# An edge sort spread in steps over both sweeps of the mixer

## The chip, the cores and the metric

The kernel runs on one core of one Trainium2 chip. The metric is the time of one execution on the device in microseconds (us). The kernel before took 2594.06 us (median of three runs, 2592.14 to 2597.83). Engines are named as the profile names them: PE is TensorE (PEld its weight loads), DVE is VectorE, ACT is ScalarE, POOL is GpSimd, SP is SyncE; a "q" behind a name (ACTq, SPq) is the part of that engine that issues instructions and DMAs.

## The reference

The kernel computes one layer of a graph network on 6250 nodes of 256 features, in fp32. Cut to what matters:

```python
xn = layernorm(x)                                     # 6250 x 256
msgs = edge_weight[:, None] * xn[dst]                 # 100,000 edges
g = segment_sum(msgs, src, 6250)                      # graph part

h0 = layernorm(xn) * ln1_w + ln1_b                    # mixer
m = (h0 @ Wx.T + bx) in 8 heads of 32
q = softmax(m @ Wq.T, over the 32);  k = softmax(m @ Wk.T, over the nodes);  v = m @ Wv.T
h = (q @ (k.T @ v)) @ Wo.T + bo + xn
mix = gelu(layernorm(h) @ W1.T + b1) @ W2.T + b2 + h  # hidden width 1024

x = x + g + mix
x = x + experts(layernorm(x))                         # 8 experts of three layers, mixed by a softmax
```

`k.T @ v` runs over all nodes, so the mixer needs two sweeps over them: sweep A makes the normalised rows `xn`, the middle values `m` and the sum `k.T @ v`; sweep B makes queries, attention output and the hidden layer. The graph part needs its edges grouped by the 128-row block of their source node.

## The kernel before, in words

The nodes are 13 chunks of 512 rows (the last is short, 106 rows). The kernel has four stages.

**Edge stage.** Each of the 128 partitions holds 782 edges. DVE and ACT count the edges per block (L1068, L458). Then each partition sorts its 929 places (edges and fillers) by key in a sorting network of 55 steps (`NET`). A step on DVE is five instructions: compare, minimum, maximum (L1137 to L1139) and two predicated copies that swap the weights (L1142, L1143). Beside it ACT copies what the step leaves in place: up to three copies of keys and one of all weights, 128x929 (all L462). Keys, weights and comparison bits each have two buffers, and a step reads one and writes the other. The predicated copies of a step wait until ACT has copied the weights of that step (`wts_moved`), and ACT's copy of weights waits for the step before (`wts_placed`). POOL meanwhile adds up the place of each unit of four edges (L330 and L336, 50 of each). After the last step ACT writes the sorted units (`units_ready`), DVE makes their addresses (`adr_ready`), and POOL scatters the units to a table in HBM with 233 indirect DMAs (L345). SP reads the table back into `recs` (L411).

**Sweep A**, 13 chunks. Per chunk DVE takes the maximum of keys (L1198), copies the values (L1205), makes the statistics and normalisation of the chunk after next twice (L1167, L1171, L1175, L1177) with a square root on ACT between (L495), and adds to the sum (L1211 to L1214, `kv_added`), for which PE's value matmuls of the next chunk (L770) wait. ACT evacuates PE's results from PSUM, takes exponentials and issues the DMAs.

**Sweep B**, 13 chunks. PE makes the hidden layer (L839) and the way down (L847) of chunk i and, between them, the attention part of chunk i + 1 (L807, L814, L821, L829). DVE does the softmax of the queries (L1255 to L1260), the residual and statistics (L1265, L1167 to L1177) and the output rows (L1276, L1278). ACT does the GELUs (L590) and evacuations. After chunk 8 DVE decodes the table to row numbers and gather indices (`decode`, L1289 to L1291), and POOL gathers the first 16 tiles of 128 rows (L362) into a ring of 16. The weights of the experts are loaded in six DMAs (L632), one a chunk, from chunk 4 on.

**Stage C**, 13 chunks: per chunk PE multiplies gathered tiles with selection matrices (L892), which DVE makes (L1328), and runs the experts. Its first chunk begins only after sweep B.

Each engine runs its own program in order; semaphores order the engines against each other. DVE and ACT run sweeps A and B in hardware loops of two chunks, with a few chunks written out at the ends.

Of the kernel before, what the change touches and what calls it, by code (L numbers as in the profile page):

```python
# [55 lines left out]
DECODE_AT = 8  # L56
# [12 lines left out]
LOAD_FROM = 4  # L69
assert GT == UNIT and LIVE <= LIST and LOADS == FULL - 2 - LOAD_FROM  # L70


def build(nc, x, src, dst, edge_weight, ln1_w, ln1_b, wx_t, bx, wq_t, wk_t, wv_t, wo_t, bo, ln2_w, ln2_b,
          w1_t, b1, w2_t, b2, wr, br, ew, eb1, eg1, ebe1, em1, ev1, eb2, eg2, ebe2, em2, ev2, ebo, out):
    with ExitStack() as ctx:
# [48 lines left out]
        with ExitStack() as early:  # L124
# [10 lines left out]
            units = eb("units", [P, UNITS, 2, UNIT])  # L135
# [14 lines left out]
            adr, row_i = eb("adr", [P, UNITS], I32), eb("row_i", [P, UNITS], I32)  # L150
        ew_l = sb("ew_l", [P, EW, D])
# [119 lines left out]
        def norm_ahead(eng, first, step):  # L271

            first()
            with eng.Fori(0, A_LOOPED) as it:
                for b in (0, 1):
                    step(it * 2 + b, b, it, CT, True, True)
            for i in range(2 * A_LOOPED, CHUNKS):
                step(i, i % 2, i // 2, CT if i < FULL else TAIL_T, i + 1 < CHUNKS, i + 2 < CHUNKS)
# [153 lines left out]
        def _(act):  # L432
# [31 lines left out]
            act.wait_ge(list_ready, 1)  # L464
            for s_, (p, k) in enumerate(NET):
                now, then = keys[s_ % 2], keys[1 - s_ % 2]
                act.wait_ge(order_known, s_)
                act.wait_ge(keys_placed, 2 * s_)
                act.wait_ge(keys_moved, s_)
                if k < p:  # L470
                    n_ = -(-LIVE // (2 * p))
                    copy(then[:, 0:k], now[:, 0:k])
                    if n_ > 1:
                        runs = [t[:, 2 * p - k:n_ * 2 * p - k].rearrange("q (b c) -> q b c", c=2 * p)[:, :, 0:2 * k] for t in (then, now)]
                        copy(*runs)
                    copy(then[:, n_ * 2 * p - k:n_ * 2 * p], now[:, n_ * 2 * p - k:n_ * 2 * p]).then_inc(keys_moved, 1)
                else:
                    act.sem_inc(keys_moved, 1)
                act.wait_ge(wts_placed, 2 * s_)
                copy(wts[1 - s_ % 2][:, 0:LIVE], wts[s_ % 2][:, 0:LIVE]).then_inc(wts_moved, 1)  # L480
            end = len(NET) % 2
            act.wait_ge(keys_placed, 2 * len(NET))
            act.wait_ge(keys_moved, len(NET))
            act.wait_ge(wts_placed, 2 * len(NET))
            for q, t in enumerate((keys[end], wts[end])):
                copy(units[:, :, q, :], t[:, 0:UNITS * UNIT].rearrange("p (g u) -> p g u", u=UNIT)).then_inc(units_ready, 1)
# [6 lines left out]
            def norm(i, b, k):  # L493
                act.wait_ge(ax_stats, 2 * i + k + 1)
                nc.scalar.activation(sd[:, :], mv[:, :, 1], ACT.Sqrt, bias=eps_ln[:, 0:1]).then_inc(ax_sd, 1)  # L495
                if k == 0:
                    act.wait_ge(axn, i + 1)
                    act.dma_start(x_rows(xn_rows, i), xa_n[b][:, :, :]).then_inc(axn_stored[b], 16)
# [18 lines left out]
            def a_first():  # L517
                norm(0, 0, 0)
                norm(0, 0, 1)
# [3 lines left out]
                norm(1, 1, 0)  # L523
                norm(1, 1, 1)

            def a_step(i, b, it, nt, more, norms):
                w = CW if nt == CT else TAIL_ROWS
                if norms and not (isinstance(i, int) and i + 3 >= CHUNKS):
# [11 lines left out]
                nc.scalar.activation(ek[:, 0:nt, :], rows(4, nt), ACT.Copy).then_inc(ek_ready, 1)  # L540
                if norms:
# [3 lines left out]
                if norms:  # L545
                    norm(i + 2, b, 1)

            norm_ahead(act, a_first, a_step)
# [62 lines left out]
            def b_step(i, b, it, mid=True):  # L611
# [17 lines left out]
            def load_experts(part):  # L629

                c = EW // LOADS
                act.dma_start(ew_l[:, bass.ds(part * c, c), :],  # L632
                              ew[bass.ds(part * (c * P), c * P), :].rearrange("(c p) h -> p c h", p=P)).then_inc(ew_loaded, 16)

            b_first()
            with act.Fori(0, LOAD_FROM // 2) as it:
                for b in (0, 1):
                    b_step(it * 2 + b, b, it)
            for half in (0, 1):
                act.wait_ge(scattered[half], SCATTERED[half])  # L640
            with act.Fori(LOAD_FROM // 2, FULL // 2 - 1) as it:
                for b in (0, 1):
                    load_experts(it * 2 + b - LOAD_FROM)
                    b_step(it * 2 + b, b, it)
            for i in (FULL - 2, FULL - 1):
                b_step(i, i % 2, i // 2, mid=i + 2 < CHUNKS)
            b_last(FULL, 0, FULL // 2)
# [7 lines left out]
            for c in range(0, EW, 2):  # L655
                nc.scalar.activation(ew_h[:, c:c + 2, :], ew_l[:, c:c + 2, :], ACT.Copy).then_inc(ew_high, 1)
# [74 lines left out]
        def _(pe):  # L731
# [180 lines left out]
            def parts(layer_, e, k):  # L912
                c = (layer_ * EXP + e) * KF + k
                return ew_h[:, c, :], ew_l[:, c, :].bitcast(F32R)
# [96 lines left out]
        def _(v):  # L1011
# [41 lines left out]
            v.sem_inc(kv_added, 1)  # L1053
# [11 lines left out]
            for k in range(1, TILES - ACT_COUNTS):  # L1065
                if k >= 3:
# [40 lines left out]
                                           op0=ALU.mult, op1=ALU.add))  # L1107
            step_on(V.tensor_tensor(shift[:, 0:TILES], base[:, 0:TILES], unit_x[:, 0:TILES], ALU.subtract))
# [19 lines left out]
            v.wait_ge(list_ready, 1)  # L1128
            for s_, (p, k) in enumerate(NET):
                low, high = pairs(keys[s_ % 2], p, k)  # L1130
                to_low, to_high = pairs(keys[1 - s_ % 2], p, k)
                w_low, w_high = pairs(wts[s_ % 2], p, k)
                w_to_low, w_to_high = pairs(wts[1 - s_ % 2], p, k)
                swap = as_pairs(swaps[s_ % 2], p, k)
                v.wait_ge(keys_placed, 2 * s_)
                v.wait_ge(keys_moved, s_)
                V.tensor_tensor(swap, low, high, ALU.is_gt).then_inc(order_known, 1)  # L1137
                V.tensor_tensor(to_low, low, high, ALU.min).then_inc(keys_placed, 1)
                V.tensor_tensor(to_high, low, high, ALU.max).then_inc(keys_placed, 1)  # L1139
                v.wait_ge(order_known, s_ + 1)  # L1140
                v.wait_ge(wts_moved, s_ + 1)
                V.copy_predicated(w_to_low, swap, w_high).then_inc(wts_placed, 1)  # L1142
                V.copy_predicated(w_to_high, swap, w_low).then_inc(wts_placed, 1)  # L1143

            v.wait_ge(step_added, TILES + 1)
            step_on(V.tensor_copy(place_i[:, :], place[:, :]))
            step_on(V.tensor_scalar(row_i[:, :], place_i[:, :], 7, None, ALU.arith_shift_right))
            V.tensor_copy(row_f[:, :], row_i[:, :])
# [342 lines left out]
```

## Time and profile before

| | us |
|---|---|
| median of three runs | 2594.06 |
| the profiled execution, its own time | 2590.68 |
| span of its trace | 2588.8 |
| edge stage, sort alone | 37.9 to 229.0 |
| sweep A | 235.4 to 428.8 |
| sweep B | 428.8 to about 981 |
| stage C | about 981 to 2588.8 |

Over the span PE is busy 82%, DVE 53%, ACT 40%, POOL 54%. "Idle before" in square brackets behind an instruction is how long its engine stood still before it, and the arrow names what ended that. PEclk is the granted TensorE clock as a share of full speed (2.4 GHz): 0.50 means the lower level, 1.2 GHz. Busy shares over the whole span say little here, since every stage has another engine that sets its pace.

### The profile page before, as it was taken

The page shows a single profiled execution, that of the slowest core. Times are in us where ns is not written, and L with a number is a line of the kernel's source. Part 1 is how long each engine was busy: PE and PEld are TensorE (multiplying, and loading weights), DVE is VectorE, ACT ScalarE, POOL GpSimd, SP SyncE. Part 2 cuts the span into 40 slices and gives each one's busy share as a digit, 9 for nine tenths or more (in the row PEclk, how much of TensorE's full clock was granted, in tenths as well). Part 3 has the DMA queues.
Part 4 walks back from the last instruction along what each step waited for, and adds up shares of the span by engine and source line. Part 5 has one row for each costly group of instructions (what it writes and reads, how often), then busy time and mean ns, then how long its engine had stood idle before and what let it go on. Part 6 is the DMA issues. An engine that isn't in the chain of part 4 may idle for free.

```text
span 2588.8 us, 37451 instructions
## 1 busy us (share of the span) xinstructions
PE 2130.3 (82%) x10197; PEld 1612.4 (62%) x10198; DVE 1368.6 (53%) x3284; ACT 1042.2 (40%) x1622; POOL 1391.3 (54%) x1356
## 2 busy tenths in 40 slices
PE   0001886899999996599989999899999999999998
PEld 0000554566666664477777777787777777777777
DVE  9997774223233233355555555455555555555555
ACT  5433654242332422144343434343534444443446
POOL 4994777710002005665757575757575756666550
PEclk9999998899999997799999999999999999999999
DMA  3001342122122203333333332333333323333360
GB/s 106 0 0 34 109 125 77 31 85 64 66 97 81 81 25 92 94 95 90 104 86 102 92 103 84 102 90 102 86 103 91 102 85 96 94 86 102 93 68 11
DMA packets 138294, 209.41 MB, mean 81 GB/s; under 512 B 47548, under 2 KB 101168, under 8 KB 138032
## 3 DMA queue, kind: packets, MB, share of 16 engines
q0 software_dynamic: 55840, 133.15, 19.5%
q10 hardware_dynamic: 57228, 66.83, 8.0%
q1 hardware_dynamic: 25092, 7.73, 1.3%
q8 instruction: 73, 1.20, 0.2%
q14 instruction: 61, 0.50, 0.1%
HBM read 177.88 MB, written 29.21 MB: 80 GB/s over the span
## 4 chain that ended last, share of the span: by engine, by line
PE 55%; DVE 15%; issue 10%; ACT 8%; POOL 7%; DMA 3%; DVEq 1%; ACTq 1%; POOLq 0%; SPq 0%
PE ps L892 14%; POOL ring L362 7%; PE ps L847 7%; PE ps L839 7%; PE ps L922 4%; PE ps L924 3%; PE ps L923 3%; ACT h_h L667 3%; DMA ring<-xn_rows,gather_idx 2%; PE ps L948 2%; PE ps L821 2%; PE ps L949 2%; PE ps L950 2%; DVE wts L1142 2%; ACT whole L666 2%
## 5 line engine op out<-in xcount | busy, mean ns | idle before, releaser
L362 POOL DMA_INDIRECT ring<-xn_rows,gather_idx x1008 | 1000.0, 992 | 979.0 <-PE ps L892 408.1
L666 ACT ACTIVATE whole<-ps,bn_t,bn_s 128x512 f32<-128x512 f32 (+1 forms) x416 | 319.9, 769 | 810.5 <-PE ps L924 690.6
L892 PE MATMUL ps<-ring,select 128*128 x2000 | 505.6, 404 | 115.2 <-SPq L421 60.9
L892 PEld LDWEIGHTS ps<-ring,select 128*128 128x128 f32 x2000 | 372.2, 197 | 230.2 <-issue 177.2
L1328 DVE TENSOR_SCALAR select<-iota,row_of,recs 128x128 f32<-128x128 f32 x1000 | 300.3, 358 | 246.9 <-PE ps L892 172.7
L1374 DVE TENSOR_TENSOR h_l<-whole,h_h 128x512 fp32r<-128x512 f32 (+1 forms) x416 | 272.1, 672 | 203.2 <-ACT h_h L667 202.5
L667 ACT ACTIVATE h_h<-ps,bn_t,bn_s 128x512 fp32r<-128x512 f32 (+1 forms) x416 | 317.3, 763 | 0.0
L345 POOL DMA_INDIRECT edge_table<-units,adr x233 | 225.2, 967 | 102.9 <-issue 77.0
L1367 DVE SCALAR_TENSOR_TENSOR x<-ps,rt,x 128x256 f32<-128x256 f32 x392 | 163.2, 477 | 161.0 <-PE ps L950 161.0
L948 PE MATMUL ps<-ew_h,h_h 128*128 128x256 f32 x784 | 231.5, 295 | 4.6 <-DVE x L1367 4.6
L949 PE MATMUL ps<-ew_l,h_h 128*128 128x256 f32 x784 | 220.6, 281 | 0.0
L950 PE MATMUL ps<-ew_h,h_l 128*128 128x256 f32 x784 | 220.2, 281 | 0.0
L746 PE MATMUL ps<-ident,hn 128*128 128x128 f32 x104 | 14.9, 292 | 211.0 <-DVE hn L1177 211.0
L847 PE MATMUL ps<-w_s,gT 128*128 128x256 f32 x784 | 181.1, 384 | 0.5 <-ACT gT L590 0.5
L839 PE MATMUL ps<-yT,w_s 128*128 128x512 f32 (+1 forms) x416 | 176.2, 577 | 2.8 <-ACT yT L583 1.5
L922 PE MATMUL ps<-h_h,ew_h 128*128 128x512 f32 (+1 forms) x416 | 169.7, 408 | 1.3 <-ACT h_h L667 1.3
L922 PE MATMUL ps<-x2T_h,ew_h 128*128 128x512 f32 (+1 forms) x416 | 165.0, 397 | 1.1 <-ACT h_h L667 1.1
L847 PEld LDWEIGHTS ps<-w_s,gT 128*128 128x128 f32 x784 | 145.3, 190 | 27.8 <-issue 8.0
L923 PE MATMUL ps<-x2T_l,ew_h 128*128 128x512 f32 (+1 forms) x416 | 162.0, 389 | 0.0
L924 PE MATMUL ps<-x2T_h,ew_l 128*128 128x512 f32 (+1 forms) x416 | 162.0, 389 | 0.0
L924 PE MATMUL ps<-h_h,ew_l 128*128 128x512 f32 (+1 forms) x416 | 160.9, 387 | 0.0
L923 PE MATMUL ps<-h_l,ew_h 128*128 128x512 f32 (+1 forms) x416 | 160.7, 386 | 0.0
(217 smaller groups left out, 3063.2 us busy)
## 6 DMA issues: line engine op xcount, KB each, us to landing
ring<-xn_rows,gather_idx POOLq DMA_INDIRECT x1008
xa<-in_x ACTq DMA_DIRECT2D x26, 512.0 KB, 3.6
xn_rows<-xa_n ACTq DMA_DIRECT2D x13, 512.0 KB, 3.0
xmid<-xmT ACTq DMA_DIRECT2D x13, 512.0 KB, 3.0
xmT<-xmid ACTq DMA_DIRECT2D x13, 512.0 KB, 5.9
xa_n<-xn_rows ACTq DMA_DIRECT2D x13, 512.0 KB, 6.4
cx<-xm_rows ACTq DMA_DIRECT2D x13, 512.0 KB, 4.8
xm_rows<-xa ACTq DMA_DIRECT2D x12, 512.0 KB, 3.4
```

What stands on the lines that cost most here:

```text
L362: pool.indirect_dma_start(ring[:, j, :], None, xn_rows, bass.IndirectOffsetOnAxis(ap=gather_idx[:, half, j % HALF:j % HALF + 1], axis=0),) ...
L666: nc.scalar.activation(whole[:, half, 0:w], src_, func, **k)
L667: nc.scalar.activation(high, src_, func, **k).then_inc(high_ready, 1)
L839: ins = mm(ps[:, 4 + m % 4, 0:w], w1_s[:, k, m * P:(m + 1) * P], yT[b][:, k, 0:w], start=k == 0, stop=k == KF - 1)
L847: mm(tile(6, j), gT[:, m, j * P:(j + 1) * P], w2_s[:, m, :], start=m == 0, stop=False)
L892: mm(ps[:, 6, 0:D], select[:, t, :], ring[:, bass.ds((q % (RING // GT)) * GT + t, 1), :], start=False, stop=False).then_inc(tiles_used, 1)
L922: mm(o, wh[:, c], xh, start=k == 0, stop=False)
L923: mm(o, wh[:, c], xl, start=False, stop=False)
L924: ins = mm(o, wl[:, c], xh, start=False, stop=k == KF - 1)
L948: mm(o, xh, wh, start=k == 0, stop=False)
L949: mm(o, xh, wl, start=False, stop=False)
L1328: V.tensor_scalar(select[:, t, :], iota[:, :], row_of[:, bass.ds(q * GT + t, 1)], recs[:, bass.ds(q, 1), 1, t], ALU.is_equal, ALU.mult).th ...
```

## The change

- The 55 steps of the sort are given out over the sweeps. Sweep A takes 2 in each even chunk and 3 in each odd one (`SORT_A`, 32 together); sweep B takes 5 in each of its first five chunks (`SORT_B`; the fifth has the last 3).
- In sweep A a step stands behind each of the two statistics of a chunk, while DVE would wait for the square root, and the third ahead of `add_kv`. In sweep B one step stands in the softmax while ACT takes the exponentials, three behind the softmax, one between the two additions of the output rows. ACT's copies are put at matching places of its program, one step ahead of DVE's in sweep B.
- The addresses and the scatter follow the fifth chunk of sweep B. The decode of the table, with it the first gathers, follows the end of sweep B. The experts' weights are loaded from chunk 6 on.
- ACT and DVE programs of both sweeps are straight code (no hardware loops); PE's stay loops.
- `kv_added` is first raised when PSUM banks 6 and 7 have been read for the counts. The store of `xn` in sweep A stands behind the evacuation of the middle values on ACT.
- `units` and `adr` lie where the experts' weights don't reach; the weights are loaded to `ew_in`, and `ew_l` is a second name for the same memory.

```diff
+LOAD_FROM = 6
+SORT_A = [2 + i % 2 for i in range(CHUNKS)]
+SORT_B = 5
+SORT_B_END = -(-(len(NET) - sum(SORT_A)) // SORT_B)
...
# ACT, sweep A
                 nc.scalar.activation(ek[:, 0:nt, :], rows(4, nt), ACT.Copy).then_inc(ek_ready, 1)
+                sort_copies(1)
                 if norms:
                     norm(i + 2, b, 0)
                 if more:
                     mid_evac(i + 1, 1 - b, it + b)
                 if norms:
+                    store_n(i + 2, b)
+                sort_copies(1)
+                if norms:
                     norm(i + 2, b, 1)
+                sort_copies(SORT_A[i] - 2)
...
# ACT, sweep B
                 q_exps(i + 1, 1 - b)
+                sorting = i < SORT_B_END
+                if sorting:
+                    sort_copies(1)
                 gelus(i, CW, HM // 2, HM)
                 q_evac(i + 1, 1 - b)
+                if sorting:
+                    sort_copies(3)
                 y_sqrt(i + 1, 1 - b)
                 y_evac(i + 1, 1 - b)
+                if i + 1 < SORT_B_END:
+                    sort_copies(1)
+                elif sorting:
+                    sorted_units()
                 store_xm(i, b, CT)
...
# DVE, sweep A
                 row_stats(xa[b], CT, stats, mv, ax_stats)
+                sort_steps(sort)
                 v.wait_ge(ax_sd, 2 * i + 1)
...
                 row_stats(xa_n[b], CT, stats, mv, ax_stats)
+                sort_steps(sort)
                 v.wait_ge(ax_sd, 2 * i + 2)
...
                 if norms:
-                    norm(i + 2, b, it + 1)
+                    norm(i + 2, b, it + 1, sort=1)
                     v.wait_ge(hn_T, i + 2)
                     norm_end(i + 2, b)
+                else:
+                    sort_steps(2)
+                sort_steps(SORT_A[i] - 2)
                 add_kv(i, b)
...
# DVE, sweep B
+            for i in range(FULL):
+                sorting = i < SORT_B_END
+                b_next(i + 1, 1 - i % 2, sorting)
+                mixed(i, i % 2, CT, sort=1 if sorting else 0)
+                if i == SORT_B_END - 1:
+                    assert sorted_[0] == len(NET)
+                    addresses()
             mixed(FULL, 0, TAIL_T)
...
             v.sem_inc(mix_done, 2)
+            v.wait_ge(head_loaded, 16)
+            decode(0, HEAD_T)
+            v.wait_ge(table_loaded, 16)
+            decode(HEAD_T, TT)
```

On DVE in one written-out chunk of sweep A, from the copy of values to the maximum of keys of the next chunk, before:

```order
L1205 COPY gT<-ps 128x1024
L1167 BN_STATS stats<-xa 128x6 x4
L1171 BN_AGGR mv<-stats 128x2 x4
L1175 RECIPROCAL rstd<-sd 128x4
L1177 TENSOR_SCALAR xa_n<-xa,mv,rstd 128x256 x4
L1167 BN_STATS stats<-xa_n 128x6 x4
L1171 BN_AGGR mv<-stats 128x2 x4
L1175 RECIPROCAL rstd<-sd 128x4
L1177 TENSOR_SCALAR hn<-xa_n,mv,rstd 128x256 x4
L1211 TENSOR_TENSOR ksum<-ksum,kscale 128x2
```

The same place on DVE now, in an early chunk, up to the second statistics:

```order
L1250 COPY gT<-ps 128x1024
L1210 BN_STATS stats<-xa 128x6 x4
L1214 BN_AGGR mv<-stats 128x2 x4
L1178 TENSOR_TENSOR swaps<-keys 128x233
L1179 TENSOR_TENSOR keys<-keys 128x233
L1180 TENSOR_TENSOR keys<-keys 128x233
L1183 COPY_PREDICATED wts<-swaps,wts 128x233
L1184 COPY_PREDICATED wts<-swaps,wts 128x233
L1218 RECIPROCAL rstd<-sd 128x4
L1220 TENSOR_SCALAR xa_n<-xa,mv,rstd 128x256 x4
L1210 BN_STATS stats<-xa_n 128x6 x4
L1214 BN_AGGR mv<-stats 128x2 x4
```

Five instructions of a sort step stand between the statistics and the reciprocal that needs the square root; the same five follow the second statistics, and in odd chunks once more ahead of the sum.

On ACT in sweep B, from the load of `x` to the square root, before:

```order
L564 DMA xa<-in_x 128x4x256
L568 ACT_TABLE_LOAD
L568 ACTIVATE qx<-qx 128x1024
L590 ACT_TABLE_LOAD
L590 ACTIVATE gT<-ps,b_s 128x512 x4
L573 ACTIVATE hT<-ps 128x512 x2
L578 ACT_TABLE_LOAD
L578 ACTIVATE sd<-mv,eps_ln 128x4
```

The same place on ACT now, in the first chunk, up to the first of the three steps behind the evacuation of the turned queries (`hT`):

```order
L596 ACTIVATE qx<-qx 128x1024
L472 ACTIVATE keys<-keys 128x4
L472 ACTIVATE keys<-keys 128x3x8
L472 ACTIVATE keys<-keys 128x4
L472 ACTIVATE wts<-wts 128x929
L618 ACT_TABLE_LOAD
L618 ACTIVATE gT<-ps,b_s 128x512 x4
L601 ACTIVATE hT<-ps 128x512 x2
L472 ACTIVATE keys<-keys 128x2
L472 ACTIVATE keys<-keys 128x3x4
L472 ACTIVATE keys<-keys 128x2
L472 ACTIVATE wts<-wts 128x929
```

The copies of one sort step stand ahead of the last four GELUs of a chunk, and those of three ahead of the square root.

## Rows read from the trace of the kernel before

**Rows 1.** Stretches: us, busy PE, PEld, DVE, ACT, POOL (instructions), PEclk, DMA share, GB/s.

```profile
37.94:229.02 191.08, 0.00 (x0) 0.00 (x0) 191.06 (x276) 76.68 (x180) 163.12 (x100) 1.00 0.00 0
259.86:413.57 153.71, 126.75 (x644) 83.44 (x644) 111.22 (x375) 90.93 (x155) 115.57 (x121) 0.98 0.36 112
471.69:968.35 496.66, 496.66 (x1920) 318.47 (x1921) 147.61 (x257) 170.34 (x216) 59.23 (x62) 1.00 0.22 69
981.20:1076.30 95.10, 57.63 (x168) 40.71 (x168) 36.16 (x101) 13.86 (x25) 67.00 (x70) 0.73 0.36 100
```

**Rows 2.** Timeline, DVE at the start: start us, duration us, engine, line, operation [idle].

```profile
233.05 0.25 DVE L1158 RECIPROCAL bn_w<-bn_w 128x16 f32<-128x16 f32 x1 [2.13 <-ACT bn_w L490]
235.40 1.41 DVE L1167 BATCH_NORM_STATS2 stats<-xa 128x6 f32<-128x256 f32 x4
```

**Rows 3.** Timeline, DVE, first instruction of some sort steps (148.19 is the 33rd step).

```profile
148.19 0.64 DVE L1137 TENSOR_TENSOR swaps<-keys 128x480 uint8<-128x480 f32 x1
...
173.85 0.61 DVE L1137 TENSOR_TENSOR swaps<-keys 128x448 uint8<-128x448 f32 x1
177.19 0.64 DVE L1137 TENSOR_TENSOR swaps<-keys 128x480 uint8<-128x480 f32 x1
...
206.57 0.61 DVE L1137 TENSOR_TENSOR swaps<-keys 128x448 uint8<-128x448 f32 x1
209.25 0.64 DVE L1137 TENSOR_TENSOR swaps<-keys 128x480 uint8<-128x480 f32 x1
```

**Rows 4.** Timeline of one chunk of sweep A, DVE and PE.

```profile
334.86 3.70 PE L753 MATMUL ps<-hT,wx_s 128*128 128x512 f32 x8 [0.27 <-ACT hT L503]
...
337.37 0.18 DVE L1175 RECIPROCAL rstd<-sd 128x4 f32<-128x4 f32 x1 [1.80 <-ACT sd L495]
...
340.57 0.38 DVE L1171 BATCH_NORM_AGGREGATE mv<-stats 128x2 f32<-128x6 f32 x4
...
340.85 1.98 PE L765 MATMUL ps<-xmT,bdkv 128*128 128x512 f32 x4 [0.50 <-ACT xmT L511]
...
341.76 0.18 DVE L1175 RECIPROCAL rstd<-sd 128x4 f32<-128x4 f32 x1 [0.81 <-ACT sd L495]
...
344.25 2.05 PE L770 MATMUL ps<-bdkv,xmT 128*128 128x128 f32 x16 [1.42 <-DVE gT L1214]
```

**Rows 5.** Timeline, PE behind longer idle times, in three stages.

```profile
247.03 5.25 PE L753 MATMUL ps<-hT,wx_s 128*128 128x512 f32 x8 [1.54 <-ACT hT L503]
...
436.69 3.75 PE L807 MATMUL ps<-bdq,xmT 128*128 128x128 f32 x16 [4.04 <-issue]
...
1015.71 3.77 PE L892 MATMUL ps<-ring,select 128*128 x8 [3.03 <-SPq L421]
```

**Rows 6.** Timeline of one chunk of sweep B, DVE and ACT.

```profile
568.06 1.22 DVE L1258 TENSOR_REDUCE qsum<-qx 128x32 f32<-128x1024 f32 x1 [4.04 <-ACT qx L568]
...
571.84 0.69 ACT L590 ACTIVATE gT<-ps,b_s 128x512 f32<-128x512 f32 x1 [0.66 <-PE ps L839]
...
583.80 1.22 DVE L1265 TENSOR_TENSOR h_mix<-ps,xa_n 128x1024 f32<-128x1024 f32 x1 [12.87 <-PE ps L822]
```

**Rows 7.** Timeline, the scatter, the table and the first gathers; the output of chunk 7.

```profile
232.11 1.24 POOL L345 DMA_INDIRECT edge_table<-units,adr  x1 [25.89 <-ACT units L462]
...
523.83 0.96 POOL L345 DMA_INDIRECT edge_table<-units,adr  x1 [5.18 <-issue]
...
536.65 0.80 SPq L411 DMA_DIRECT2D recs<-edge_table  x2
...
803.60 1.22 DVE L1278 TENSOR_TENSOR xa<-xa,ps 128x1024 f32<-128x1024 f32 x1 [7.24 <-PE ps L848]
...
813.21 0.99 POOL L362 DMA_INDIRECT ring<-xn_rows,gather_idx  x1 [278.89 <-DMA gather_idx<-idx]
...
988.28 0.95 POOL L362 DMA_INDIRECT ring<-xn_rows,gather_idx  x1 [155.31 <-PE ps L892]
```

**Rows 8.** DMA issues: KB each, median us to landing.

```profile
recs<-edge_table SPq DMA_DIRECT2D x1, 1312.0 KB, 6.0
```

More of the change, by code:

```diff
@@ L277, in norm_ahead, with a_straight @@
             for i in range(2 * A_LOOPED, CHUNKS):
+                step(i, i % 2, i // 2, CT if i < FULL else TAIL_T, i + 1 < CHUNKS, i + 2 < CHUNKS)
+        def a_straight(first, step):
+            first()
+            for i in range(CHUNKS):
                 step(i, i % 2, i // 2, CT if i < FULL else TAIL_T, i + 1 < CHUNKS, i + 2 < CHUNKS)
@@ L462, in copy @@
                 return nc.scalar.activation(to, of, ACT.Copy)
[L464 to L486, printed above, removed]
+            moved = [0]
+            def sort_copies(count):
+                for s_ in range(moved[0], min(moved[0] + count, len(NET))):
+                    p, k = NET[s_]
+                    now, then = keys[s_ % 2], keys[1 - s_ % 2]
+                    act.wait_ge(list_ready, 1)
+                    act.wait_ge(order_known, s_)
+                    act.wait_ge(keys_placed, 2 * s_)
+                    act.wait_ge(keys_moved, s_)
+                    if k < p:
+                        n_ = -(-LIVE // (2 * p))
+                        copy(then[:, 0:k], now[:, 0:k])
+                        if n_ > 1:
+                            runs = [t[:, 2 * p - k:n_ * 2 * p - k].rearrange("q (b c) -> q b c", c=2 * p)[:, :, 0:2 * k] for t in (then, now)]
+                            copy(*runs)
+                        copy(then[:, n_ * 2 * p - k:n_ * 2 * p], now[:, n_ * 2 * p - k:n_ * 2 * p]).then_inc(keys_moved, 1)
+                    else:
+                        act.sem_inc(keys_moved, 1)
+                    act.wait_ge(wts_placed, 2 * s_)
+                    copy(wts[1 - s_ % 2][:, 0:LIVE], wts[s_ % 2][:, 0:LIVE]).then_inc(wts_moved, 1)
+                    moved[0] += 1
@@ L487, in _, with sorted_units @@
+            def sorted_units():
+                end = len(NET) % 2
+                act.wait_ge(keys_placed, 2 * len(NET))
+                act.wait_ge(keys_moved, len(NET))
+                act.wait_ge(wts_placed, 2 * len(NET))
+                for q, t in enumerate((keys[end], wts[end])):
+                    copy(units[:, :, q, :], t[:, 0:UNITS * UNIT].rearrange("p (g u) -> p g u", u=UNIT)).then_inc(units_ready, 1)
             act.wait_ge(params, 16 * N_PARAMS)
@@ L527, in a_step @@
                 w = CW if nt == CT else TAIL_ROWS
-                if norms and not (isinstance(i, int) and i + 3 >= CHUNKS):
+                if norms and i + 3 < CHUNKS:
                     act.dma_start(xa[1 - b][:, :, :], x_rows(x, i + 3)).then_inc(ax[1 - b], 16)
```

144 lines of the change are left out of this document (66 added, 78 removed).

## The prediction

> **What bounds the kernel now.** I read the stretches by stage first. In the sort (191.08 us) DVE is busy all the time and PE not at all; in sweep A PE is busy 126.75 of 153.71 us over eleven chunks and DVE 111.22; in sweep B PE is busy without a gap; in the first chunk of stage C PE is busy 57.63 of 95.10 us, and POOL's 70 gathers (one per 1.25 us) fill 88 of them [rows 1]. So the sort is bound by DVE, sweep B by PE, the start of stage C by POOL. The timeline then says what bounds sweep A: a chunk takes 153.71 / 11 = 13.97 us, DVE's only waits in it are 1.80 and 0.81 us for ACT's square roots and a short one for values, and PE's value matmuls wait 1.42 us for DVE's sum [rows 4]. It is a loop through DVE with little slack.
>
> **1. The front.** The sort no longer stands ahead of sweep A. DVE reaches the scale factors at 37.7 us, where the sort began, instead of 233.05; the 2.35 us from there to the first statistics (235.40) stay [rows 2]. 37.7 + 2.35 = 40.1, so sweep A starts 195.3 us earlier: **-195.3**. POOL's sums of places (163.12 us busy [rows 1]) now lie beside sweep A and are wanted only in sweep B.
>
> **2. Sweep A.** 32 steps come in. The first 32 took 148.19 - 37.94 = 110.25 us, 3.45 each [rows 1, 3]. In a chunk with two steps, the first stands in the wait of 1.80 us, the second where DVE waits 0.81 us [rows 4]. The first pushes the reciprocal from 337.37 to 338.9 (+1.55; ACT's square root, behind the copies of the step, comes just then), the second goes on from 342.5 and ends 345.9, where the reciprocal stood at 341.76 (+4.14 in all). Period at full PE clock: 13.9 + 4.1 = 18.0 us, with a third step 21.5. ACT's copies of a step are about 1.7 us and are done before DVE's predicated copies ask for them.
>
> But PE then ends its key matmuls at about 342.8 [rows 4] and waits until DVE's sum, some 6 us, where it waits 1.42 now. Behind waits of 3.03 and 4.04 us the trace shows PE at the lower clock level: 8 matmuls of 256 columns took 3.77 us, 16 of 128 columns took 3.75 us against 2.05, and eight of 512 columns at the start of sweep A took 5.25 against 3.70 [rows 4, 5]. So I expect each chunk of sweep A to begin at 1.2 GHz. Then values come 1.8 us later, the two turns of 8 each 0.9 later, and ACT's evacuation, the copies of the step and the square root behind them: the first reciprocal is late by a further 3.3 us, the whole chunk by 3.7. Periods 21.7 and 25.2. The rest of PE's wait is then still 4.8 us, so it is stable. Of the eleven full chunks six have two steps and five three: 6 x (21.7 - 13.9) + 5 x (25.2 - 13.9) = 103. The last two chunks take 5 steps, 17.2 us, of which a wait of DVE for PE in the tail hides a little: +14. Steps also run slower beside POOL: a 448-wide step took 3.34 us at 173.85 and 2.68 us at 206.57, when POOL was done [rows 3]. POOL will end at about 200 us, halfway through sweep A, so some 15 steps save 0.6 each (-9), and DVE's own instructions of the early chunks lose, estimated, 4. Sum **+113**. Bounds: 75 if the clock stays up (6 x 4.1 + 5 x 7.6 + 12), 135 if every PE instruction of the chunk is slow.
>
> The Trainium skill, "TensorE: Matmul & The Clock Gate", in "Why this matters for your kernels", says that idle gaps between bursts of matmuls drop the clock to half; the trace agrees (3.75 us against 2.05, above), and without the rule the change would gain 38 us more.
>
> **3. Sweep B.** 23 steps in five chunks. DVE waits 4.04 us for the exponential and 12.87 us for the attention output [rows 6]; one step fits into the first, three (10.4 us, from the end of the softmax at 571 to about 582) into the second, which ends at 583.80 [rows 6], and the fifth into a wait of 7.24 us ahead of the output [rows 7]. What is left is ACT: the copies of one step, 1.6 us, stand ahead of the last four GELUs. The last GELU, at 571.84 now only 0.66 us behind PE [rows 6], comes 0.9 us late, and PE's way down waits for it: 5 x 0.9 = 4.6, **+5**. Bounds: 0, and 25 if a step overlaps the attention output by its whole 3.45 us in each chunk and the square root is late with it. Straight code on ACT and DVE instead of loops: the sort was straight code too and DVE has no gap in it (191.06 of 191.08 [rows 1]), so nothing; the cover is the same slack.
>
> **4. The start of stage C.** A chunk of sweep B takes 496.66 / 12 = 41.4 us [rows 1], and chunk 7's output is added at 803.60, so chunk 4's ends at 803.60 - 3 x 41.3 + 1.22 = 681 [rows 7]. From the end of the sort to the first scatter were 232.11 - 229.02 = 3.1 us [rows 1, 7], so the scatter starts at 684 in the clock of before. It takes 536.65 - 232.11 = 304.5 us to the read of the table [rows 7], thus 988.5, while sweep B ends at 981.2. The whole table lands 6.0 us later [rows 8], its small head, which the first decode needs, I put at 2; from decode (804.8) to the first gather were 8.4 us [rows 7]. First gather: 988.5 + 2 + 8.4 = 999. Sixteen tiles at 1.25 us: the seventeenth leaves at 1019, where it left at 988.28 [rows 7]: **+31**, since from there POOL sets the pace of the chunk [rows 1]. The rest of the table (994.5, decoded 997) and the weights' first split lie under it. Bounds: +24 if the scatter is hidden wholly, +45 if two or three more pauses of POOL like the one of 5.18 us that it had in sweep B [rows 7] come in.
>
> **Sum.** -195.3 + 113 + 5 + 31 = -46. On the profiled execution's own 2590.7 that is 2544.4; the median of the runs is 3.4 higher, so **2548 us** to compare with 2594.
>
> **The rivals.**
> (a) The clock stays up in sweep A. For it: in sweep A now it is 0.98 [rows 1], with waits of 1.42 us; and PE has work for 12 of 20 us. Against it: the waits grow past 3.03 us. Time: 2548 - 38 = 2510.
> (b) Sweep B doesn't hide the steps. For it: the three steps end only 2 us ahead of the attention output, and each waits for ACT. Against it: PE puts two more tiles of the way down between the attention output and the turn of the normalised rows, so a late DVE meets slack first. Up to 25 instead of 5, with the scatter unchanged: 2568.
> (c) Slower: in sweep A the two engines' programs meet badly. Each pair of DVE step and ACT copies then costs the copies on top, 1.8 us (0.8 keys, 1.0 weights), since ACT's second copies stand behind PE's middle matmuls: 32 x 1.8 = 58, 2606. It is slower from 46 / 32 = 1.4 us exposed per step. For it: at the low clock ACT's second copies are done only 1.3 us before DVE asks. Against it: ACT is busy 90.93 of 153.71 us [rows 1] and the periods grow.
> (d) The sort does not leave the path at all (sweep A waits for something else at the front, as the parameters): their DMAs are done before the sort, during which the DMA share is 0.00 [rows 1], so I give it next to nothing.
>
> **How the numbers follow.** Forecast 0.45 (2530 to 2565), (a) 0.25, (b) 0.15, (c) 0.10, others, either way, 0.05. The bounds add to 2500 and 2600; leaving out a tenth at each end, the range is 2503 to 2592. Changes under 0.2% (5 us) can't be told from none here. Only (c) and half of the others lie above 2594: faster 0.84, same 0.04, slower 0.12.
>
> **What would show it.** First statistics at 40 us. Periods of sweep A between 21 and 26 us, alternating by 3.5, granted clock in it 0.6 to 0.8 instead of 0.98; about 1.0 and periods of 18 and 21.5 mean (a). Sweep B: first five chunks near 42.2 us, PE waiting for GELUs, the rest 41.2; the scatter ends some 7 us after sweep B; PE has a hole of some 25 us between sweep B and the first selection matmuls. The forecast is wrong if sweep A grows by less than 85 or more than 140 us, or if stage C has its first chunk more than 45 us later after sweep B than before.

## The result and the profile after

The changed kernel took 2512.91 us (median of four runs, 2511.85 to 2514.85) against 2595.49 for the kernel before: ratio 0.9684, 95% interval 0.9667 to 0.97, that is 82.6 us less. The forecast was 2548. Its profiled execution took 2513.11 us, with a span of 2511.0 against 2588.8.

To split the span into stages I take four marks on VectorE that both kernels have: the maximum of keys of the first chunk of sweep A, the reciprocal behind sweep A, the last addition of sweep B's output rows, and the maximum of the router's scores, whose first one closes the start of stage C. The answer on one line gives them (name, count, min/median/max ns, first and last start in us). For the changed kernel:

```profile
L1243 DVE TENSOR_REDUCE kchunk<-ps x13: 368/1214/1218, 66.1 to 315.4; 128x2 f32<-128x1024 f32 x12, 128x2 f32<-128x212 f32 x1
L1284 DVE RECIPROCAL rk<-ksum x1: 165/165/165, 324.2 to 324.2; 128x2 f32<-128x2 f32 x1
L1321 DVE TENSOR_TENSOR xa<-xa,ps x13: 421/1220/1222, 410.8 to 876.5; 128x1024 f32<-128x1024 f32 x12, 128x256 f32<-128x256 f32 x1
L1386 DVE TENSOR_REDUCE rmax<-rt x13: 186/186/188, 1015.9 to 2464.0; 128x4 f32<-128x32 f32 x13
```

The stages of every kernel in this text, from these marks (us; 47 to 48 us follow the last mark in each; median is that of the kernel's runs, and beside it that of the kernel before, run along with it):

| kernel | front | sweep A | sweep B | start of C | rest of C | median | kernel before beside it |
|---|---|---|---|---|---|---|---|
| before | 259.9 | 168.8 | 550.2 | 113.6 | 1449.5 | 2595.5 | |
| changed | 66.1 | 258.1 | 552.3 | 139.4 | 1448.1 | 2512.9 | 2595.5 |
| e4_straight_code_alone | 259.9 | 165.2 | 550.1 | 112.6 | 1444.2 | 2582.0 | 2594.7 |
| e10_straight_sweep_a_alone | 260.6 | 165.7 | 550.2 | 113.1 | 1453.1 | 2589.1 | 2596.8 |
| e5_pool_sums_later | 66.5 | 249.0 | 552.5 | 140.4 | 1445.3 | 2503.0 | 2594.7 |
| e2_no_steps_in_a | 66.2 | 172.0 | 552.5 | 139.5 | 1470.4 | 2448.1 | 2594.7 |
| e12_no_steps_in_a_code_refilled | 67.3 | 167.6 | 552.3 | 140.8 | 1448.9 | 2427.4 | 2592.4 |
| e1_pe_kept_busy | 67.9 | 278.5 | 552.1 | 140.3 | 1444.5 | 2526.7 | 2594.7 |
| e8_pe_kept_busy_fitted | 67.2 | 250.7 | 552.3 | 139.5 | 1468.3 | 2522.4 | 2596.8 |
| e14_tensor_code_moved | 70.3 | 257.2 | 552.7 | 140.8 | 1465.0 | 2533.5 | 2592.4 |
| e6_six_steps_a_chunk_in_b | 67.7 | 257.0 | 552.1 | 113.0 | 1446.1 | 2486.7 | 2596.8 |
| e9_six_steps_and_sums_later | 65.9 | 251.6 | 552.1 | 113.0 | 1444.8 | 2477.9 | 2596.8 |
| e13_all_three_edits | 68.7 | 240.1 | 552.2 | 112.3 | 1444.7 | 2466.0 | 2592.4 |

From before to changed: front -193.8, sweep A +89.3, sweep B +2.1, start of C +25.8, rest -1.4, together -77.8 with the tail. (The runs give 82.6, since the profiled execution of before, 2590.68 us, was 4.8 us below the median of its runs.)

The stretches of the changed kernel, eleven chunks of sweep A, five chunks of sweep B with steps, and the first chunk of stage C, columns as in [rows 1]:

```profile
66.13:297.89 231.76, 142.47 (x644) 103.57 (x644) 194.58 (x510) 126.49 (x241) 79.56 (x73) 0.81 0.21 72
359.00:577.50 218.50, 210.91 (x809) 134.68 (x810) 134.24 (x234) 101.82 (x172) 0.00 (x0) 0.97 0.14 46
878.80:1004.00 125.20, 60.31 (x168) 42.14 (x168) 43.34 (x114) 13.85 (x25) 88.32 (x92) 0.69 0.38 108
```

In sweep A VectorE is now busy 194.58 of 231.76 us, TensorE 142.47, where it was TensorE 126.75 and VectorE 111.22 of 153.71 [rows 1]: VectorE now sets the pace, and the granted clock went from 0.98 to 0.81. GpSimd's 70 gathers of the first chunk of C were 67.00 us of busy time before; now 92 instructions stand in that stretch, since the first gathers and the last four instructions of the scatter fall into it.

One chunk of sweep A in the changed kernel (timeline, VectorE and TensorE) answers to [rows 4]:

```profile
173.16 3.68 PE L806 MATMUL ps<-bdkv,xmT 128*128 128x128 f32 x16 [3.70 <-DVE gT L1259]
176.67 1.04 PE L782 MATMUL ps<-ident,hn 128*128 128x128 f32 x8
176.88 1.23 DVE L1250 COPY gT<-ps 128x1024 f32<-128x1024 f32 x1 [2.25 <-PE ps L806]
...
179.25 3.70 PE L789 MATMUL ps<-hT,wx_s 128*128 128x512 f32 x8 [0.67 <-ACT hT L524]
```

The value matmuls run at the lower level behind TensorE's wait (3.68 us, 2.05 in [rows 4]), and VectorE waits 2.25 us for them. But the next eight transposes take 1.04 us and the eight 512-column matmuls 3.70, their full-speed time [rows 4]. In most chunks the transposes are slow in part, and in two of them wholly, as here:

```profile
235.56 3.78 PE L806 MATMUL ps<-bdkv,xmT 128*128 128x128 f32 x16 [8.70 <-DVE gT L1259]
239.13 1.92 PE L782 MATMUL ps<-ident,hn 128*128 128x128 f32 x8
242.59 3.70 PE L789 MATMUL ps<-hT,wx_s 128*128 128x512 f32 x8 [0.37 <-ACT hT L524]
```

From the second chunk on, the 512-column matmuls behind them took 3.70 us every time. So the clock takes the value matmuls in full and, at most, the transposes behind them. What VectorE waited for over the eleven chunks (waits: total us, times, longest), and the same wait for values in the kernel before:

```profile
DVE gT L1250 <- PE ps L806: 21.7, 10, 2.4
DVE wts L1183 <- ACT wts L472: 6.3, 9, 1.7
```

```profile
DVE gT L1205 <- PE ps L770: 6.2, 10, 0.6
```

The start of stage C (timeline of SP, VectorE, GpSimd and TensorE), answering to [rows 7]; sweep B's last addition is at 876.48:

```profile
884.96 0.80 SPq L421 DMA_DIRECT2D recs<-edge_table  x2
886.79 0.20 DVE L1333 TENSOR_SCALAR row_of<-recs 128x64 int32<-128x64 int32 x1 [9.89 <-DMA recs<-edge_table]
891.73 0.84 DVE L1333 TENSOR_SCALAR row_of<-recs 128x1312 int32<-128x1312 int32 x1 [4.41 <-DMA recs<-edge_table]
892.71 1.61 POOL L372 DMA_INDIRECT ring<-xn_rows,gather_idx  x1 [8.89 <-DMA gather_idx<-idx]
895.87 0.39 PE L922 MATMUL ps<-zero_row 1*128 1x256 bf16 x1 [19.50 <-issue]
```

VectorE waits 9.89 us for the table that SP reads only when the scatter is over, and TensorE stands still for 19.50 us.

### The profile page after: what moved, and what is told of

Its sections match the earlier page's. It is cut to its first block, busy times and chain, and to the rows that moved or that the text cites. A ratio compares the mean times of both kernels' runs of the same rounds, so it can differ in the third digit from the quotient of the medians.

```text
span 2511.0 us, 36984 instructions
## 1 busy us (share of the span) xinstructions
PE 2159.2 (86%) x10197; PEld 1638.0 (65%) x10198; DVE 1343.9 (54%) x3284; ACT 1034.4 (41%) x1622; POOL 1329.6 (53%) x1356
## 3 DMA queue, kind: packets, MB, share of 16 engines
q0 software_dynamic: 55840, 133.15, 20.6%
## 4 chain that ended last, share of the span: by engine, by line
PE 46%; POOL 16%; issue 13%; DVE 11%; ACT 8%; DMA 3%; DVEq 2%; ACTq 0%; POOLq 0%; SPq 0%
PE ps L928 15%; POOL edge_table L355 9%; POOL ring L372 7%; PE ps L958 4%; PE ps L960 4%; PE ps L959 3%; PE ps L883 3%; DMA ring<-xn_rows,gather_idx 3%; ACT h_h L703 3%; PE ps L984 3%; PE ps L985 2%; PE ps L986 2%; ACT whole L702 2%; PE ps L806 2%; PE ps L875 1%
## 5 line engine op out<-in xcount | busy, mean ns | idle before, releaser
L928 PE MATMUL ps<-ring,select 128*128 x2000 | 511.3, 406 | 115.6 <-SPq L431 64.2
L984 PEld LDWEIGHTS ps<-ew_h,h_h 128*128 128x128 f32 x784 | 149.8, 191 | 15.0 <-DVE x L1404 8.3
```

The lines of the kernel that those rows point to most:

```text
L928: mm(ps[:, 6, 0:D], select[:, t, :], ring[:, bass.ds((q % (RING // GT)) * GT + t, 1), :], start=False, stop=False).then_inc(tiles_used, 1)
L984: mm(o, xh, wh, start=k == 0, stop=False)
```

## The experiments

### What the steps cost in sweep A

The 32 steps of sweep A are left out with their ScalarE copies; the edges are then not fully sorted, and the gather's indices are cut to 12 bits, so the output is not the reference's.

```diff
+            take = sort_steps
+            sort_steps = lambda count: None
             a_straight(a_first, a_step)
+            sort_steps = take
...
```

> The kernel after, with the 32 sort steps of sweep A left out (DVE and ACT parts); the 23 of sweep B and all else stay, gather indices are cut to 12 bits. It isolates what sweep A pays. Theory 1 (nearly each step lies on DVE's loop): sweep A is as short as before, 169 us from the first maximum of keys to the masked sum, PE's clock there back at about 0.98; 89 us less than the kernel after: about 2424 us. Rival (a good part of the 89 us is not the steps but POOL's sums beside DVE's own instructions): sweep A stays at 185 us or more, 2440 us or more, with DVE's own normalisations longer in the first chunks than in the last.

Measured: ratio 0.9431 (0.9414 to 0.9449), 2448.1 us, 64.8 us below the changed kernel and 24 above what the theory expected. Sweep A is 86.1 us shorter (258.1 to 172.0), close to the 89 of the theory: 2.7 us a step. But the rest of stage C, where nothing was changed, took 22.3 us more. The waits of stage C name an odd one:

```profile
DVE select L1378 <- issue: 74.3, 91, 7.3
```

The longest such stand of VectorE, at a turn of stage C's loop, is 7.3 us; it waits for nothing that the profile shows. In the changed kernel the line reads

```profile
DVE select L1365 <- issue: 65.4, 97, 3.9
```

The stands of this line add up to only 8.9 us more, so they alone are not the 22 us. Removing the steps had moved VectorE's code of stage C forward. So the next kernel leaves the steps out too, but puts as many instructions back where they cost nothing:

```diff
                 sort_steps(sort)
+                if 1 <= i <= 10:
+                    for k in range(16):
+                        if i > 1 or k > 2:
+                            v.wait_ge(list_ready, 1)
+                        V.memset(spare[0:1, (i - 1) * 16 + k:(i - 1) * 16 + k + 1], 0.0)
                 v.wait_ge(mlp_ps, i + 1)
```

> The kernel without the 32 sort steps of sweep A once more (the order of the edges is then not the sorted one, and the gather's indices are cut to 12 bits), but with as many instructions of VectorE put back as the steps were, 160 memsets of one element and 157 waits that are always met, in chunks 1 to 10 of sweep B ahead of the wait for mlp_ps, where VectorE waits for TensorE anyway. Without the steps sweep A was 86 us shorter and the rest of stage C 22 us longer (1470.4 against 1448.1 us), five of its chunks by 4 to 6 us each; at such a loop turn VectorE stood 7.34 us without anything to wait for where the changed kernel's stood 3.7. Theory (where VectorE's code of stage C lies decides how long it stands at the turn of its loop): stage C comes back to 1448 us and the kernel to 2448 - 22 = 2426 us (2422 to 2432). Rival (the edges that are not in order, or the cut indices, make stage C's gathers and one-hots slower): it stays at 1470 us and the kernel at 2446 to 2450.

Measured: 0.9359 (0.9343 to 0.9374), 2427.4 us, where 2426 was expected; the rest of stage C is 1448.9 us again, and the wait reads

```profile
DVE select L1384 <- issue: 63.0, 102, 3.7
```

More instructions made the kernel 21 us faster. The price of 32 steps in sweep A, with what they do to TensorE's clock, is 86 to 91 us, and the 21 us in the rest of stage C went with the place of the code.

### TensorE's clock in sweep A

Unread matmuls fill TensorE's wait ahead of the value matmuls:

```diff
                 ins.then_inc(k_ps, 1)
+                if norms:
+                    for _ in range(34 if b == 0 else 14):
+                        mm(ps[:, 7, 256:512], ident[:, :], wx_s[:, 0, :], start=True, stop=True)
                 pe.wait_ge(kv_added, i + 1)
```

> The kernel after, with extra matmuls (ident by wx_s, 256 columns, into a part of a PSUM bank that nobody reads) that PE runs in sweep A where it waits for DVE's sum: 34 in even chunks, 14 in odd ones. They compute nothing that is used. Theory 1 (the granted clock costs sweep A only the slower value matmuls, 3.7 instead of 2.05 us, so 1.7 us per chunk): the clock rises from 0.81 to about 1.0, DVE's wait for the values falls from 2.2 to about 0.6 us, eleven chunks give 18 us back: ratio to before 0.961, 2494 us. Rival A (the clock costs what the prediction had, 3.7 us per chunk): 40 us, 2472 us. Rival B (the clock is not what makes the values late): same as the kernel after, 2513 us.

Measured: 0.9736 (0.972 to 0.9753), 13.8 us slower than the changed kernel instead of faster. The timeline of one chunk and the stretch of sweep A:

```profile
200.56 14.84 PE L805 MATMUL ps<-wx_s,ident 128*128 128x256 f32 x68
215.23 1.95 PE L809 MATMUL ps<-bdkv,xmT 128*128 128x128 f32 x16
217.22 1.23 DVE L1253 COPY gT<-ps 128x1024 f32<-128x1024 f32 x1 [5.31 <-PE ps L809]
```

```profile
67.90:300.00 232.10, 220.48 (x1112) 174.71 (x1111) 177.85 (x469) 117.09 (x224) 75.77 (x71) 0.99 0.20 67
```

The clock did stay up (0.99) and the value matmuls took 1.95 us. But the filling was twice as long as I had counted (14.84 us for 34 matmuls, which the profile records as 68, in a gap of some 10), so VectorE waited 5.31 us. That is my mistake of size, and the run doesn't price the clock. The same with 17 and 7:

> The changed kernel with 17 and 7 matmuls whose result nobody reads (128x256, into a free part of a PSUM bank), in turn ahead of the value matmuls of eleven chunks of sweep A, instead of the 34 and 14 of the run before this one. There each such matmul took 0.436 us, twice what I had counted, so that 34 of them took 14.84 us in a gap of TensorE of about 10 us; 17 take 7.4 us and 7 take 3.1 us, and the gaps in the trace of the changed kernel are 7.3 to 10.8 us ahead of the even chunks and 3.7 to 7.4 us ahead of the odd ones. Theory (the clock costs what the value matmuls lose): value matmuls in 1.95 us instead of 3.78, VectorE's wait ahead of its PSUM copy back to 0.6 us from 2.3, 1.7 us a chunk over eleven chunks = 19 us: 2513 - 19 = 2494 us (2490 to 2500). Rival: the gaps that are left are enough to lower the clock again, or the chunk is set by VectorE and the copy's wait only moves to another place: 2508 to 2515 us.

Measured: 0.9709 (0.9693 to 0.9725), 2522.4 us, above both expectations. Sweep A did gain, but 7.4 us (258.1 to 250.7): idle of 3 to 6 us was left in some chunks, more than I had allowed for, and there the value matmuls still took 3.2 to 3.8 us. And the rest of stage C took 1468.3 us, 20.2 more. Its waits and a turn of TensorE's loop there:

```profile
PE ps L998 <- issue: 22.7, 10, 3.3
```

```profile
1510.64 0.27 PE L998 MATMUL ps<-ident,rt 128*8 128x128 f32 x1 [1.77 <-issue]
1513.60 0.80 PE L998 MATMUL ps<-ident,rt 128*8 128x128 f32 x3 [2.69 <-issue]
1514.05 0.78 PE L961 MATMUL ps<-x2T_h,ew_h 128*128 128x512 f32 x1
1514.63 0.63 PE L962 MATMUL ps<-x2T_l,ew_h 128*128 128x512 f32 x1
```

The same wait and turn in the changed kernel:

```profile
PE ps L995 <- issue: 8.2, 5, 1.8
```

```profile
1512.53 0.60 PE L995 MATMUL ps<-ident,rt 128*8 128x128 f32 x4 [1.84 <-issue]
1512.88 0.48 PE L958 MATMUL ps<-x2T_h,ew_h 128*128 128x512 f32 x1
1513.20 0.40 PE L959 MATMUL ps<-x2T_l,ew_h 128*128 128x512 f32 x1
```

At each of five turns TensorE stands twice instead of once, and the matmuls behind the second stand run at 0.63 us instead of 0.40, the lower clock level. To tell the place of the code from the filling itself, the changed kernel with nothing but 41 tiny matmuls at the very front, where TensorE is idle:

```diff
             pe.wait_ge(params, 16 * N_PARAMS)
+            for _ in range(41):
+                mm(ps[:, 5, 0:8], ident[:, :], ident[:, 0:8], start=True, stop=True)
```

> The changed kernel with 41 matmuls of 128x8, whose result nobody reads, at the very front of TensorE's program, where it stands idle for 13.7 us ahead of the first transposes. That is as many as the fitted filling of sweep A had put into TensorE's code ahead of stage C, and there stage C's rest took 1468.3 us instead of 1448.1: at ten turns of its loop TensorE stood 22.7 us without anything to wait for, against 8.2 us at five. Theory (only the place of the code matters): stage C's rest takes 1468 us again and the kernel 2530 us (2525 to 2537). Rival (the filled sweep A itself, its heat or its clock, did it): nothing changes, 2512 to 2516 us.

Measured: 0.9771 (0.9755 to 0.9788), 2533.5 us, 20.6 slower than the changed kernel; rest of stage C 1465.0, 16.9 more (the front was 4.2 us longer), and

```profile
PE ps L997 <- issue: 23.0, 10, 3.8
```

With as many instructions as in e8 ahead of stage C, and no filling in sweep A, the second stand is back. With 82 instead of 41 (e1, and e13 below) it is gone:

```profile
PE ps L998 <- issue: 7.8, 5, 1.7
PE ps L1001 <- issue: 8.3, 5, 1.9
```

So the place of the code is the cause, and not the filling. What happens there is not shown. The Trainium skill, "Runtime: NRT & Kernel Launch", in "Instruction fetch mechanics", says that each engine streams its code in blocks and that a taken branch to a block that is not at hand stalls it for a fetch; that rule fits the stands at loop turns in e2, e8 and e14, but the profile shows them only as "issue", and no run here shows the fetch itself.

### GpSimd's sums beside sweep A

```diff
             pool.wait_ge(jumps_ready, 1)
+            pool.wait_ge(kv_masked, 1)
```

> The kernel after, with one more wait: POOL begins its 100 sums of places only when sweep A's sum is masked, so they lie beside sweep B. Theory 1 (POOL and DVE slow each other, by about 0.6 us a step of the sort and a bit on DVE's own instructions in the first four or five chunks): sweep A loses about 8 to 15 us, sweep B gains at most 2, total about 2502 us. Rival (POOL's sums cost DVE nothing, the early chunks are long for other reasons): sweep A same within 3 us, total 2513 us or, if sweep B suffers, more.

Measured: 0.9644 (0.9628 to 0.9661), 9.9 us faster than the changed kernel; sweep A 249.0 instead of 258.1, every other stage within 3 us. GpSimd's sums (107.6 us of work) slow VectorE beside them, and nobody wants them before the addresses. The first step of the first chunk and the normalisation behind it, in the changed kernel and then here:

```profile
73.56 1.56 DVE L1183 COPY_PREDICATED wts<-swaps,wts 128x465 f32<-128x465 uint8 x1 [1.01 <-ACT wts L472]
76.23 1.79 DVE L1220 TENSOR_SCALAR xa_n<-xa,mv,rstd 128x256 f32<-128x256 f32 x4
```

```profile
73.75 1.20 DVE L1184 COPY_PREDICATED wts<-swaps,wts 128x465 f32<-128x465 uint8 x1 [1.00 <-ACT wts L473]
76.04 1.38 DVE L1221 TENSOR_SCALAR xa_n<-xa,mv,rstd 128x256 f32<-128x256 f32 x4
```

The statistics behind it took 1.41 and 1.40 us. The Trainium skill, "SBUF — State Buffer", in "SBUF: two separate sides", says that a VectorE instruction with two SBUF inputs and a GpSimd instruction that reads SBUF exclude each other. The run agrees in kind (1.56 us against 1.20 for the predicated copy); the size is 9.1 us of sweep A for 100 GpSimd instructions.

### Straight code alone

The kernel before, with both sweeps of VectorE and ScalarE written out, the second name `ew_in` that this needs, and no step moved:

> The kernel before, with ACT's and DVE's programs of both sweeps written out as straight code (and the experts' weights under the second name ew_in, which that needs); sort, scatter and decode stay where they were. Theory 1 (straight code is worth nothing, DVE and ACT wait for others in both sweeps): same as before within 3 us, 2595 us. Rival (loop overhead is part of the gain; sweep A's loop runs through DVE): sweep A shorter by 0.1 to 1 us a chunk, up to 13 us faster than before.

Measured: 0.9954 (0.9938 to 0.9969), 12.7 us faster than before. The total is the rival's (up to 13), its reason, the loop turns of sweep A, only in part. The trace gives 3.6 us to sweep A, nothing to sweep B, 1.0 to the start of C and 5.3 to the rest of C. With sweep A alone straight:

> The kernel before with sweep A alone written as straight code for VectorE and ScalarE; sweep B stays in its loops, and nothing of the sort moves. Straight code in both sweeps gave 12.7 us (2582.0 against 2594.7), of which the trace shows only 3.7 us in sweep A (165.2 against 168.9 us), nothing in sweep B (550.1 against 550.2) and 6 us in stage C, whose code it does not touch. If the gain is sweep A's loop turns and no more, 2590 to 2592 us here. If all of it hangs on sweep A's code (what ScalarE and VectorE fetch later than they do from a loop included), 2582 us. If it hangs on sweep B's code or on the chip's scatter from program to program, 2595 us less the 3.7 us at most.

Measured: 0.9966 (0.9952 to 0.9979), 2589.1 us, 7.7 us faster and nearest to the first of the three expectations; 3.1 us of it is in sweep A's trace. The 3 to 4 us of sweep A are seen in both traces. The rest of the gain isn't placed: the rest of stage C was 1444.2 us in one trace and 1453.1 in the other, with code of C that only lies elsewhere; the profiled execution of the second was also its longest. That it is the place of the code again is likely after the runs above, but no run shows it for these two.

### The start of stage C

Six steps a chunk in sweep B instead of five, so that the scatter begins a chunk earlier, and the decoding moved into the last full chunk of sweep B (ScalarE's copies and `sort=2` follow suit, not shown):

```diff
-SORT_B = 5
+SORT_B = 6
...
                 sort_steps(sort)
+                if table:
+                    v.wait_ge(head_loaded, 16)
+                    decode(0, HEAD_T)
+                    v.wait_ge(table_loaded, 16)
+                    decode(HEAD_T, TT)
                 v.wait_ge(mlp_ps, i + 1)
```

> The changed kernel with six sort steps in a chunk of sweep B instead of five, so that 23 steps take four chunks and not five: the addresses and the scatter come one chunk of sweep B (41.6 us) earlier, near 540 us; the read of the table then falls about 842 us, ahead of the end of sweep B at 876 us, and the decoding of it is put into the twelfth chunk of sweep B, where VectorE waits for TensorE. Theory (the start of stage C is 25.8 us longer than before because the scatter, 302 us of GpSimd, ends 7 us after sweep B instead of long before it): the 25.8 us come back, sweep B is at most 2 us longer for the sixth step and the decoding: 2488 us (2484 to 2494). Rival (the start of stage C is longer for another reason, such as the ScalarE copies of the expert weights that stand behind sweep B or the gathers' 16 in flight, and the read of the table is not what is waited for): 2503 to 2513 us.

Measured: 0.9571 (0.9554 to 0.9588), 2486.7 us. The start of stage C is 113.0 us, that of the kernel before, and sweep B is no longer (552.1). Its timeline:

```profile
848.32 0.80 SPq L421 DMA_DIRECT2D recs<-edge_table  x2
...
863.20 0.99 POOL L372 DMA_INDIRECT ring<-xn_rows,gather_idx  x1 [16.02 <-DMA gather_idx<-idx]
...
880.86 0.28 PE L922 MATMUL ps<-zero_row 1*128 1x256 bf16 x1 [4.18 <-issue]
```

The table is read, decoded and gathered from before sweep B ends at 876.8, and TensorE stands 4.18 us there instead of 19.50. The 25.8 us were the late scatter and the decoding behind it: with both earlier, all of it is back.

### Together

> Both of the edits that should pay, together: six steps a chunk in sweep B with the decoding in its twelfth chunk, and GpSimd's running sums of unit starts only after sweep A is over (kv_masked), where they had given 9.9 us by themselves. The sums, some 110 us of GpSimd from 316 us, end near 426 us, over 100 us before the addresses are due. If the two gains are of different stages they add: 2513 - 10 - 25 = 2478 us (2472 to 2486). If the later sums delay what the earlier scatter wants (GpSimd not free by 540 us, or slower sort steps in sweep B), they don't: 2485 to 2503 us.

Measured: 0.9545 (0.9527 to 0.9563), 2477.9 us, as expected: gains of different stages add.

> Six steps a chunk in sweep B with the decoding inside it, GpSimd's sums after sweep A, the fitted filling of 17 and 7 unread matmuls in sweep A, and 41 tiny ones at the front of TensorE's program, so that TensorE's code of stage C lies where it lay in the run with 34 and 14 (82 more instructions ahead of it, and stage C's rest at 1444.5 us). Without the filling it took 2477.9 us. Filling gained 7.4 us of sweep A beside GpSimd's sums, where up to 3.5 us of idle were left in a chunk; with the sums gone the gaps are 5.2 to 9.7 us where 17 or 7 matmuls stand in turn, so idle of 0.3 to 3 us is left: 7 to 14 us less, 2464 to 2471 us. If the place of the code isn't what made stage C longer, its 20 us stay: 2485 to 2491.

Measured: 0.9512 (0.9496 to 0.9528), 2466.0 us, the fastest kernel here with nothing of the computation left out: 126 us or 4.9% below the kernel before beside it, 47 below the changed one's median. Filling now gives 11.5 us of sweep A (251.6 to 240.1), of which 2.8 go back in a longer front, and with the extra 41 matmuls at the front the rest of stage C keeps its 1444.7. Stretches of sweep A without and with filling, of two kernels (e9, then e13; the granted clock goes from 0.82 to 0.95):

```profile
65.90:290.00 224.10, 143.40 (x644) 104.29 (x644) 184.97 (x505) 126.33 (x241) 0.00 (x0) 0.82 0.22 75
```

```profile
68.70:290.00 221.30, 190.45 (x949) 143.99 (x948) 190.85 (x517) 129.65 (x249) 0.00 (x0) 0.95 0.22 76
```

## Why the prediction was right or wrong

The direction was right, and the time lies inside the range that I gave, near its fast end. The sum was 32 us of trace short (-46 forecast, -77.8 measured), most of it in sweep A. The time landed on that of rival (a), 2510, whose mechanism did not happen: the clock did fall, to 0.81. That the two agree is chance.

**The front (-195.3).** Right: first statistics at 40.63 us, 194.8 earlier.

**Sweep A (+113; measured +89.3).** This is the step that missed. The clock fell and the value matmuls came late, as I had said; one term was mis-sized, what the clock costs a chunk. I took 3.7 us: 1.8 from the slow value matmuls and, behind them, two slow turns, a late evacuation and a first reciprocal late by a further 3.3. The traces show the value matmuls slow (3.2 to 3.8 us), the transposes behind them slow in part, in two chunks wholly (1.04 to 1.92), and the 512-column matmuls at full speed. The lateness did not reach the reciprocal: VectorE waited for square roots only 3.2 us in all eleven chunks. It waited 2.2 us for the values instead of 0.6, so 1.6 a chunk. Over eleven chunks the difference is 11 x 2.1 = 23 us, as much as was missed (24). This 1.6 is read from waits; filling the gaps gave back 7.4 us (e8) and 11.5 (e13) of the 17 in sweep A, in part because it left gaps. One of my own rows spoke against a slow chunk. The eight 512-column matmuls at the start of sweep A took 5.25 us [rows 5], where all at the lower level would be 7.4, so the level rose within the group. The wait right ahead of them was 1.54 us, not 3.03 or more; the long one lay ahead of the transposes before them:

```profile
243.55 1.94 PE L746 MATMUL ps<-ident,hn 128*128 128x128 f32 x8 [208.43 <-DVE hn L1177]
```

Smaller terms: the terms of my sum add to 112, not 113. GpSimd's sums ended at about 149 us and not at 200, since its instructions ran faster than beside the dense sort (rows below); their whole cost was 9 us (e5). Straight code took 3.6 us off (e4). These go the same way as the clock, so the steps themselves must have cost some us more than I put; no run separates that. Steps and clock together cost 86 to 91 us (e2, e12). Of the signs that I named, the granted clock was 0.81, just above 0.6 to 0.8, and the periods ran from 17.0 to 24.3 us, not from 21 to 26. The first of GpSimd's two instructions of a sum, grouped by line (busy us, mean ns), before and changed:

```profile
L330 POOL TENSOR_SCALAR step<-unit_no,unit_x,jump 128x233 f32<-128x233 f32 x50 | 117.6, 2352 | 39.1 <-DVEq L1111 34.1
```

```profile
L340 POOL TENSOR_SCALAR step<-unit_no,unit_x,jump 128x233 f32<-128x233 f32 x50 | 70.0, 1400 | 39.3 <-DVEq L1147 34.2
```

**Sweep B (+5; measured +2.1).** Right. The way down waits a little for the GELUs (1.6 us in all), and the chunks with steps took 41.6 to 41.8 us, where I had said 42.2. VectorE is still 2.09 us early for the attention output:

```profile
397.16 1.23 DVE L1307 TENSOR_TENSOR h_mix<-ps,xa_n 128x1024 f32<-128x1024 f32 x1 [2.09 <-PE ps L858]
```

A sixth step cost nothing (e6), so rival (b) is refuted with room to spare.

**Straight code (0).** Wrong: alone it is worth 12.7 us by the runs (e4), of which the trace places 3.6 in sweep A. I had argued from a stage that was straight already, which says nothing of loop turns.

**The start of C (+31; measured +25.8).** Right in mechanism and nearly in size. In the clock of before (978.9 - 876.5 = 102.4 us to add at this point) the scatter began at 683.8 where I said 684, and the table was read at 987.4, not 988.5. The first gather came at 995.1 instead of 999: from the decoding of the head to it were 5.9 us, not 8.4.

**Rivals.** (c) is refuted: VectorE waited 6.3 us in all for ScalarE's copies in eleven chunks, not 1.8 us a step. (d) is refuted by the front.

## What to carry to other kernels

Work that goes into an engine's waits in a loop through that engine costs what exceeds the wait, and then what the other engine's new idle time does to its clock; read from a burst behind a wait of that length how many groups are slow, not only how slow. A late hand-over at a stage's end (here the scatter) is the cheapest thing to move: one chunk earlier gave back 26 us. And before explaining a change in a stage that wasn't touched, look there for time at loop turns in which an engine waits for nothing: the place of code alone moved this kernel by 17 to 21 us.

## What the runs showed of the hardware

- 41 matmuls of 8 columns, run once at the front, made stage C 17 us longer (1448.1 to 1465.0): at each of five turns of its loop TensorE stood 4.6 us instead of 1.6, and matmuls behind ran at the lower clock level (0.63 us instead of 0.40). With 82 ahead it was 1.6 again. On VectorE the same: without the 32 steps' instructions its longest stand at a turn was 7.3 us instead of 3.9, and putting 317 others in their place took 21 us off the kernel.
- Behind a wait of 3.70 us TensorE ran one group of matmuls at 1.2 GHz (3.7 us) and the next, with eight transposes, at 2.4 (1.04 us). Behind one of 8.70 us the transposes were slow too (1.92 us), behind one of 10.79 us they were not (1.04 us); the 512-column matmuls behind them took 3.70 us each time.
- The same GpSimd instruction (128x233, one input and two scalars) took 2.35 us in the mean beside a VectorE that did nothing but sort, and 1.40 beside sweep A with its steps. The other way round, a predicated copy of 465 took VectorE 1.56 us beside it and 1.20 without.
